# Second attention: the order of three kinds of transfer in SyncE's queue

### Which function is being tuned?

```python
idx = jnp.arange(T)
rel = jnp.tril(idx[:, None] - idx[None, :])
rk = embk[rel]
rv = embv[rel]
att = jnp.einsum('bhtd,bhsd->bhts', q, k) * scale + jnp.einsum('bhtd,tsd->bhts', q, rk)
att = jnp.where(causal[None, None], att, -jnp.inf)
att = jax.nn.softmax(att, axis=-1)
y = jnp.einsum('bhts,bhsd->bhtd', att, v) + jnp.einsum('bhts,tsd->bhtd', att, rv)
y = y.transpose(0, 2, 1, 3).reshape(B, T, C)
return y @ w_proj
```

### Which lines change?

Only the order of the stores and loads issued by SyncE in the last part of a period is changed. With P for a store of exponentials, S for a store of biases and L for a load of skewed biases, a full period read P0 S0 P1 L0 S1 P2 L1 P3 S2 S3 L2 L3 and now reads P0 S0 P1 S1 L0 P2 S2 L1 P3 S3 L2 L3. In the first period, p = -2, which has no P, S0 L0 S1 L1 S2 S3 L2 L3 becomes S0 S1 L0 S2 L1 S3 L2 L3. The waits within each helper, the sizes and the number of transfers are the same.

```diff
--- before.py
+++ after.py
@@ -809,25 +809,14 @@
                     load_keys(p // 4 + 1)
                     load_values(p // 4 + 1)
                 probs, bias = -1 <= p < NU - 1, p < NU - 2
-                if probs:
-                    store_probs(p + 1, 0)
+                for t in range(4):
+                    if probs:
+                        store_probs(p + 1, t)
+                    if bias:
+                        store_bias(p + 2, t)
+                        if t:
+                            load_bias(p + 2, t - 1)
                 if bias:
-                    store_bias(p + 2, 0)
-                if probs:
-                    store_probs(p + 1, 1)
-                if bias:
-                    load_bias(p + 2, 0)
-                    store_bias(p + 2, 1)
-                if probs:
-                    store_probs(p + 1, 2)
-                if bias:
-                    load_bias(p + 2, 1)
-                if probs:
-                    store_probs(p + 1, 3)
-                if bias:
-                    store_bias(p + 2, 2)
-                    store_bias(p + 2, 3)
-                    load_bias(p + 2, 2)
                     load_bias(p + 2, 3)
 
         @block.gpsimd
```

### Where does the old version spend its time?

How to read it: one execution, slowest core, us unless ns; L and a number is a source line. 1 busy time by engine, 2 the same in 40 slices (tenths; PEclk the granted TensorE clock), 3 DMA queues, 4 the chain that set the end, 5 groups by cost and what they waited for, 6 DMA issues and landing times. The chain is left out here.

```text
span 3325.5 us, 73205 instructions
## 1 busy us (share of the span) xinstructions
PE 3024.1 (91%) x28756; PEld 1362.8 (41%) x28756; DVE 2537.2 (76%) x4696; ACT 2316.0 (70%) x4177; POOL 336.5 (10%) x1109
## 2 busy tenths in 40 slices
PE   9669999999999999997997499999999999999888
PEld 6412333333333333333775144444444444545443
DVE  7688999999999999991775485958686777768345
ACT  3237888888888888886453277677777777776755
POOL 0220000000000000001664100010000000100000
PEclk9879999999999999999999599999999999999999
DMA  5520101010101010000134898988898989888311
GB/s 192 169 82 11 43 11 43 11 43 11 43 11 43 11 43 11 11 2 1 58 108 148 263 305 280 304 284 279 277 301 283 304 272 303 285 291 297 103 67 39
DMA packets 340375, 469.23 MB, mean 141 GB/s; under 512 B 28256, under 2 KB 314944, under 8 KB 337472
## 3 DMA queue, kind: packets, MB, share of 16 engines
q1 hardware_dynamic: 337408, 462.70, 43.0%
q10 hardware_dynamic: 576, 1.57, 0.2%
q0 software_dynamic: 2048, 0.27, 0.1%
HBM read 249.18 MB, written 214.70 MB: 139 GB/s over the span
## 5 line engine op out<-in xcount | busy, mean ns | idle before, releaser
L573 DVE TENSOR_REDUCE b_MX<-b_pS 128x2 f32<-128x1024 f32 x1024 | 1204.9, 1221 | 132.4 <-PE b_pS L462 121.5
L556 ACT ACTIVATE b_PT<-b_pST 128x512 f32<-128x512 f32 x2048 | 1064.6, 601 | 221.6 <-PE b_pST L491 221.5
L491 PE MATMUL b_pST<-b_QS,b_KS 98*32 98x512 bf16 (+1 forms) x8192 | 629.3, 383 | 8.0 <-ACT b_PT L556 7.1
L1027 DVE TENSOR_REDUCE f_MX<-f_pS 128x1 f32<-128x512 f32 (+3 forms) x896 | 468.1, 583 | 87.2 <-PE f_pS L877 44.3
L504 PE MATMUL b_pO<-b_PT,b_V 128*32 128x512 f32 x4096 | 531.7, 595 | 0.2 <-ACT b_PT L556 0.2
L990 ACT ACTIVATE f_PT<-f_pST 128x768 f32<-128x768 f32 (+3 forms) x480 | 339.2, 717 | 250.6 <-PE f_pST L935 247.5
L491 PEld LDWEIGHTS b_pST<-b_QS,b_KS 98*32 98x32 bf16 (+1 forms) x8192 | 218.0, 95 | 535.3 <-ACT b_PT L556 390.1
L462 PE MATMUL b_pS<-b_KS,b_QS 64*128 64x512 bf16 x2048 | 367.1, 394 | 62.5 <-DVE b_MX L573 30.7
L993 ACT ACTIVATE f_PT<-f_pST 128x1024 f32<-128x1024 f32 (+2 forms) x448 | 370.7, 865 | 60.5 <-PE f_pST L877 60.2
L1033 DVE CUSTOM_DVE_ANT_0 f_BD<-f_pS,f_BD 128x384 f32<-128x384 f32 (+2 forms) x512 | 254.7, 529 | 151.9 <-PE f_pS L875 69.3
L875 PE MATMUL f_pS<-f_KS,f_QS 96*128 96x512 bf16 (+3 forms) x1004 | 288.1, 338 | 47.6 <-DVE f_MX L1033 25.1
(11 more groups left out here) (189 smaller groups left out, 2919.0 us busy)
## 6 DMA issues: line engine op xcount, KB each, us to landing
f_BD<-RS SPq DMA_DIRECT2D x128, 768.0 KB, 5.5
PS<-f_BD SPq DMA_DIRECT2D x112, 768.0 KB, 7.1
RS<-f_RB SPq DMA_DIRECT2D x128, 512.0 KB, 6.7
f_REL<-PS SPq DMA_DIRECT2D x128, 512.0 KB, 8.7
QKS<-a_PARTS SPq DMA_DIRECT2D x32, 384.0 KB, 4.4
b_QS<-QKS SPq DMA_DIRECT2D x384, 32.0 KB, 2.1
QKS<-m_PARTS SPq DMA_DIRECT2D x32, 384.0 KB, 4.4
f_QS<-QKS SPq DMA_DIRECT2D x192, 64.0 KB, 5.5
```

The source lines that it names most:

```text
L491: ins = nc.tensor.matmul(bank[k:k + DP, :], KS[u // UNITS % 2][rows, h, j * P + k:j * P + k + DP], QS[u % 4][rows, h, :], start=True, stop ...
L556: nc.scalar.activation(PT[s % PTS][:, h, :], pST[n % ST_BANKS][:, :], ACT.Exp).then_inc(st_taken, 1)
L573: nc.vector.tensor_reduce(part, pS[n % S_TILES][:, :, :], AX_X, ALU.max).then_inc(item_taken, 1)
L1027: nc.vector.tensor_reduce(MX[g % 2][:, h, 3 - cc:4 - cc], bank[:, 0:width], AX_X, ALU.max).then_inc(item_taken, 1)
```

### What were the times without the change?

| quantity | before |
|---|---|
| median of 3 runs, us | 3327.45 (3318.23 to 3332.39) |
| profiled execution, us | 3327.33 |
| span of its records, us | 3325.5 |
| PE busy, whole span | 3024.1 us (91%) |
| DVE busy, whole span | 2537.2 us (76%) |
| ACT busy, whole span | 2316.0 us (70%) |
| queue q1 (all large transfers) | 462.70 MB, 43.0% of 16 engines' span |

### Faster or slower?

Faster: a run takes 0.73% less time than it did.

The kernel after took 3301.96 us (median of 7 runs, 3298.03 to 3308.19) against 3327.45 us before (7 runs, 3318.23 to 3332.39). The ratio is 0.9927 with a 95% interval of 0.9912 to 0.9942: a gain of about 24 us, 19 to 29 us by the interval.

What follows compares the result with a forecast made beforehand. The prediction took TensorE to bound the steady part of the second attention, with the DMA engines close behind. It summed 2 us there and 6 us at the start to 8 us off 3327.45: about 3319 us, range 3306 to 3330 us.

Steps and rivals of the forecast that it cites:

- both mechanisms: Second attention: a store pair between store and load shortens SyncE's steady waits; at the start later biases come earlier.
- The start's term: Start of the second attention: half to two thirds of VectorE's bias waits of 5.33 and 4.60 us gained, about 6 us.
- The steady term: Steady part of the second attention: SyncE's store waits mostly shrink, but engines lose little to these transfers; 2 us back.
- The feared way to the other side: Eight shortest units: loads held for products, next unit lacks biases, 2 us lost each; 3340 us; over 0.5% slower: 0.07.

### Why was the prediction wrong?

In what follows S0 to S3 are a period's stores of biases, L0 to L3 the skewed loads that read them back, P0 to P3 the stores of exponentials. A unit is one block of 512 queries for four heads, with 4, 8, 12 or 16 steps of keys; it is measured from the copy of one output to the next. The start reaches from the first copy of products to the first unit's output, the steady part from there to the last unit's output.

The main cause: in the order before, SyncE's queue stood at a skewed load until the store just ahead of it had landed, and the stores behind it waited too. In two places that delay reached TensorE. At the start of the second attention, where little other work is there to hide it, the new order made the start 66.84 us instead of 77.49 us, 10.7 us. In the units with 12 steps of keys, of which seven are measured, it took their sum from 340.73 us to 331.52 us, 9.2 us. With the new order in the first two periods alone the kernel gained about 12 us, with it in all the others alone about 9 to 10 us, of about 24 us for both.

**The direction and both mechanisms were named, the sum was a third of the truth.** The forecast was 3319 us with a range of 3306 to 3330 us; 3301.96 us lies below it, a gain of 0.73% where within 0.5% had been held likeliest. The two terms as the traces measure them, 10.7 and 6.3 us, make 17 us and would have put the forecast at about 3310 us; the rest of the difference is taken up under what is not settled.

**The start's term was mis-sized: 6 us forecast, 10.7 us measured.** The prediction took half to two thirds of two waits of VectorE, 5.33 and 4.60 us. Between its first copy and the first unit's output VectorE waited six times for a bias, 19.8 us in all, of which the first 5.26 us stays; TensorE waited another 6.0 us for REL (the exponentials read back skewed), whose loads stand behind the last bias load in the same queue. After the change these two were 11.1 and 3.1 us, and TensorE's own waits for VectorE's additions of a bias fell with them from 19.5 to 11.2 us. In a start where every step feeds the next, the thing to count was the whole stretch's idle time by releaser, less the first round trip, not two waits picked from it: the same half to two thirds of 19.8 + 6.0 - 5.3 us would have been an estimate of 10 to 14 us.

**The steady term was the failed step: 2 us forecast, 6.3 us measured, as 9.2 us gained less 2.9 us lost elsewhere.** The prediction took the biases to be wanted only in the next unit, read the 8.8 us of VectorE's waits for them as small change, and asked neither where they lay nor what made them. Of the 7.6 us in the steady part 6.7 us were waits for one kind of bias, that of tile 0 for the next unit, all in units with 12 steps. Their story is in SyncE's queue. The kernel before, around the end of a unit with 8 steps (start us, length us, operation, times), whose output is copied at 2275.72 us:

```profile
2258.42 3.78 SPq L742 DMA_DIRECT2D f_KS<-QKS  x6
2262.25 0.58 SPq L748 DMA_DIRECT2D f_V<-VS  x1
2262.93 0.38 SPq L772 DMA_DIRECT2D PS<-f_BD  x1
2263.40 1.56 SPq L755 DMA_DIRECT2D RS<-f_RB  x1
...
2277.55 0.37 SPq L764 DMA_DIRECT2D f_BD<-RS  x1
```

Keys and values, 2.5 MB, go out first; the store S0 behind them is issued at 2263.40 us, and the load L0 that waits for it at 2277.55 us, 14.2 us later and 1.8 us after the unit is over. VectorE then stands still for it in the next unit (same columns, idle before it in brackets):

```profile
2283.44 0.56 DVE L1033 CUSTOM_DVE_ANT_0 f_BD<-f_pS,f_BD 128x384 f32<-128x384 f32 x1 [2.37 <-DMA f_BD<-RS]
```

The kernel after, the same unit, output copied at 2262.09 us:

```profile
2245.37 0.56 SPq L755 DMA_DIRECT2D RS<-f_RB  x1
...
2259.33 0.37 SPq L764 DMA_DIRECT2D f_BD<-RS  x1
```

S0 takes as long to land (14.0 us to L0), but both come sooner: L0 is issued 2.8 us before the unit's end, 4.6 us earlier in relation to it. The reason lies one period back. Counted from the output of the unit before, the queue had reached P0 of this period after 23.9 us, and now reaches it after 19.5 us. Both moves have a part in that: over the seven units with 8 steps ahead of a unit with 12, S0 is issued on average 23.9 us after the output before in the old order, 21.5 us with S1 alone moved, 21.8 us with S2 alone moved and 20.3 us with the whole change. What stands ahead of S0 is settled by the kernel with the old order and only the loads of keys and values put behind the biases. In the same unit its L0 follows S0 by 6.7 us and is issued 9 us before the unit's end,

```profile
2258.83 0.55 SPq L755 DMA_DIRECT2D RS<-f_RB  x1
...
2265.53 0.38 SPq L764 DMA_DIRECT2D f_BD<-RS  x1
```

the waits shrink to 0.2 us, the 12-step units take 47.36 us each, and the kernel gains about 11 us (ratio 0.9966) without the change.

The Trainium skill, "DMA: Bandwidth & Descriptors", section "Anatomy of one DMA — SWDGE (gpsimd) path", says that a DMA's wait on a semaphore is served by the sequencer that issues it, ahead of the dispatch. The rows of the kernel before agree for SyncE: from 2263.40 to 2277.55 us its queue issued only the one P1 that stood ahead of L0, and S1 went out right behind L0.

**A wait can cost more than its length.** In the unit in which VectorE waited 2.37 us, the window from output to output shows it, before and then after:

```profile
2275.72:2326.76 51.04, 46.74 (x496) 23.09 (x495) 42.23 (x100) 33.87 (x52) 3.38 (x14) 0.97 0.83 270
```

```profile
2262.09:2309.45 47.36, 45.03 (x496) 22.33 (x495) 41.87 (x100) 33.76 (x51) 3.36 (x14) 1.00 0.85 286
```

3.7 us are lost, of which 2.0 us is TensorE's wait for VectorE and 1.7 us is the same 496 matmuls taking 46.74 instead of 45.03 us at a mean granted clock of 0.97. TensorE's wait ended at 2284.06 us, and from 2285 to 2290 us the mean granted clock was 0.69, between the levels 2.4 GHz (1.00) and 1.2 GHz (0.50). But this did not happen each time. Another unit of the kernel before, where VectorE waited 2.32 us and TensorE 2.0 us, kept a clock of 1.00 and lost 2.4 us; with the new order in the first two periods alone, TensorE's waits of 1.7 and 2.5 us both came with a mean clock of 0.97 over the unit.

**The feared way to the other side barely showed.** L0 and L1 were held for products as foreseen (the queue waits 275.4 us for the copies to RB instead of 23.5), yet no bias came late by it in the steady part. So the prediction was right to give this way a small chance. A small price stood elsewhere: the shortest units took 2.2 us more in all, 1.1 us of it in the one where TensorE waited 1.0 us for REL. The kernel with S2 alone moved shows 1.7 us more in the same units, the one with S1 alone none, which points to the early S2 as what delays REL there.

**What is not settled.** The compared executions differ by another 8.4 us outside the stretches that the change touches: 3.7 us before the first copy and 4.7 us behind the last unit's output. The code of the stages there is the same, and over the seven traces of this study the first copy lies anywhere from 1843.8 to 1850.1 us and the end takes 168.0 to 172.9 us, the earliest and the latest first copy both with a changed order, and a short end also where the steady part kept the old one. The end is long where TensorE's mean granted clock in it is low: 0.90 for 172.9 us before, 0.94 for 168.2 us after. So these 8.4 us cannot be credited to the change by the traces. The two halves timed by themselves add up to about 22 us, which the interval of 19 to 29 us covers. Timed again beside the experiments, the kernel before took 3324.02 us (23 runs) and 3323.02 us (17 runs) instead of 3327.45 us; the kernel after was not timed again, so 3 to 4 us of the 24 may be the first sample's. Likewise each steady part but one holds two or three units with 16 steps of keys that took 46.7 us at a mean clock of 0.96, where the others took 45.2 us, at places that change from trace to trace. The slow ones and the fast ones alike have one stop of TensorE of 1.4 us, waiting for ScalarE, 24.6 us into the unit; over the 5 us behind it the mean clock was 0.66 to 0.69 in every slow one and 1.00 in every fast one. The kernel with keys and values moved had no slow one. Whether it owes the 3 us that this is worth to its edit is open.

### What carries over to other kernels?

Where one queue issues a store and the load that reads it back, put independent stores between them. Price it by where an engine stands idle for the load: add up the idle time by releaser over the whole fill of the pipeline, and for each steady wait find which transfer it is and what large transfer stands ahead of its store. A total of hundreds of microseconds of waiting in a DMA queue says little, but a few waits of 2 us that recur in one kind of unit point at a fixable collision, here keys and values issued ahead of an urgent store. Two remedies did the same for the units hit: move the large loads behind the urgent store and its load, or bring the whole queue forward.

### What did the runs show of the hardware?

A 512 KB store that took 3.3 us from issue to the dependent load at the start (1850.72 to 1853.97 us) took 14.2 us behind 2.5 MB of keys and values in the same queue, and 6.7 us at the same place once they were moved behind it.

After a stop of TensorE of 2.0 us the granted clock was 0.69 from 2285 to 2290 us in one unit and stayed at 1.00 in another. After the stop of 1.4 us in each unit with 16 steps of keys, the next 5 us had a mean clock of 0.66 to 0.69 in some units and 1.00 in others of the same kernel.

A core that ran alone moved 400 GB/s between SBUF and DRAM over 10 us of the start (kernel after, 1875.13 to 1885.13 us).
